# Rotary probabilities transposed whole, inverse roots by groups on GpSimd, and a memory read whose set-up and reductions are placed elsewhere

## The edit

In the rotary block the four 32-row transposes of a tile's probabilities become one transpose of all 128 rows on VectorE, and ScalarE copies the four diagonal blocks into place. The square root on ScalarE and the reciprocal on VectorE become one power of -0.5 on GpSimd, in groups of four tiles. The gather's ring grows from 4 to 6 buffers, and the loads of later weights start when 13 tiles have their rows. The lags move by one, TensorE runs a dozen filler matmuls first, and the clearing of two tiles goes from GpSimd to VectorE.

The set-up of the memory read moves into the causal mixture, in the place of filler matmuls. In the main loop the sums of squares and the gate logits swap their operands: the data were stationary and two or eight columns moved, and now a small matrix is stationary and the data move in four strips of 32 columns; VectorE transposes the result back. The gate softmax drops its own max subtraction, sum and scaling: ScalarE's exponential takes a bias and gives the sum, and the division is part of the last add.

```diff
+class InverseRoots:
+    def group(self, pool, g):
+        k, four = self.k, slice(4 * g, 4 * g + 4)
+        pool.wait_ge(self.stats_ready.sem, self.stats_ready.after(g + 1))
+        pool.tensor_scalar(k.rstd[:, four], k.mv[:, four, 1], EPS, None, ALU.add).then_inc(self.var_ready.sem, 1)
+        pool.wait_ge(self.var_ready.sem, self.var_ready.after(g + 1))
+        pool.tensor_tensor(k.rstd[:, four], k.rstd[:, four], k.half[:, 0:4], ALU.pow).then_inc(self.ready.sem, 1)
+class PowerNorm(GroupNorm):
+    def power(self, pool, g):
+        pool.wait_ge(self.var_ready.sem, self.var_ready.after(g + 1))
+        r = self.k.rstd[:, 4 * g:4 * g + 4]
+        pool.tensor_tensor(r, r, self.k.half[:, 0:4], ALU.pow).then_inc(self.ready.sem, 1)
...
 # rotary_attention
+                sp.wait_ge(rows_added.sem, rows_added.after(T - 4))
                 for tag in ("f1", "a2", "f2"):
                     k.fetch(sp, tag)
...
-                in_stages(k, (2, add_rows), (0, lambda t: take(t) if t >= 4 else None), (11, divide), (6, normalise), (8, rotate),
+                for t in range(6):
+                    take(t)
+                in_stages(k, (10, divide), (2, by_fours(lambda g: norm.power(pool, g))), (5, normalise), (7, rotate), (0, add_rows),
+                          (4, lambda t: take(t + 6) if t + 6 < T else None), (14, by_fours(lambda g: then.norm.power(pool, g))),
                           (18, lambda t: then.normalise(pool, t)))
...
+                keep_busy(k, pe, 3, 12)
...
+                def place(t):
+                    act.wait_ge(probs_turned.sem, probs_turned.after(t + 1))
+                    if t >= 2:
+                        act.wait_ge(pv_in.sem, pv_in.after(t - 1))
+                    for b in range(B):
+                        rows = slice(32 * b, 32 * b + 32)
+                        last = act.copy(PB[rows, t % 2, :, rows], PC[rows, t % 2, :, :])
+                    last.then_inc(probs_ready.sem, 1)
...
-                    for b in range(B):
-                        rows = slice(32 * b, 32 * b + 32)
-                        last = dve.transpose(PB[rows, t % 2, :, rows], SC[rows, t % 3, :, :])
-                    last.then_inc(probs_ready.sem, 1)
+                        dve.wait_ge(probs_ready.sem, probs_ready.after(t - 1))
+                    dve.transpose(PC[:, t % 2, :, :].rearrange("p h n -> p (h n)"), SC[:, t % 3, :, :].rearrange("p h n -> p (h n)")).then_inc(probs_turned.sem, 1)
...
 # the set-up of the memory read, now in the causal mixture
+class MemoryFold:
+    def square(self, act):
+        act.activation(self.squares[:, :, :], self.k.w["a2"]["m1"][:, :, 0, :], ACT.Square).then_inc(self.squared.sem, 1)
+    def lengths(self, dve):
+        dve.tensor_reduce(self.length[:, :], self.squares[:, :, :], AX.X, ALU.add).then_inc(self.length_ready.sem, 1)
+    def normalise(self, pool):
...
+        pool.tensor_tensor(self.length[:, :], self.length[:, :], self.k.half[:, 0:4], ALU.pow).then_inc(self.cleared.sem, 1)
...
+            pool.tensor_tensor(flat, flat, self.length[:, :].unsqueeze(2).broadcast_to([P, 4, P]), ALU.mult).then_inc(self.slots_ready.sem, 1)
...
+        pool.memset(self.xt[C:P, :, :], 1.0).then_inc(self.cleared.sem, 1)
+    def fold(self, pe):
+        for n in range(4):
+            bank = self.VALUES_BANKS[n // 2]
+            for c in range(NC):
+                pe.matmul(ps[:, bank, (n % 2) * D:(n % 2 + 1) * D], w["vt"][:, c, n, :], w["wout"][:, c, :], start=(c == 0), stop=(c == NC - 1))
+            for c in range(NC):
+                last = pe.matmul(ps[:, self.VALUES_BANKS[0], 2 * D + 16 * n:2 * D + 16 * n + 16], w["vt"][:, c, n, :], w["wgate"][:, c, n, :],
+                                 start=(c == 0), stop=(c == NC - 1))
+        last.then_inc(self.folded.sem, 1)
+        pe.wait_ge(self.slots_ready.sem, self.slots_ready.after(3))
+        for bank, name in zip(self.SLOTS_BANKS, ("m1", "m2")):
+            for g in range(4):
+                last = pe.transpose(ps[:, bank, g * P:(g + 1) * P], w[name][:, g, :, :].rearrange("p a d -> p (a d)"), k.ident[:, :])
+    def keep(self, act):
...
+            act.copy(self.VO[:, n, :], ps[:, self.VALUES_BANKS[n // 2], (n % 2) * D:(n % 2 + 1) * D])
...
 # causal_mixture
+                    if t == 1:
+                        pe.wait_ge(fold.kept.sem, fold.kept.after(1))
...
-                in_stages(k, (2, scores), (0, queries_and_keys), (1, lambda t: keep_busy(k, pe, 5, 4) if t == 0 else None), (6, project), (5, values))
+                in_stages(k, (2, scores), (0, queries_and_keys), (1, lambda t: fold.fold(pe) if t == 0 else None), (6, project), (5, values))
...
 # memory_read, TensorE
-            keep_busy(k, pe, 0, 4)
...
                 for g in range(NG):
-                    pe.matmul(ps[:, 3, 2 * g:2 * g + 2], SQ[:, t % 2, g, :], w["pair"][:, :], start=True, stop=True)
+                    for b in range(P // 32):
+                        rows = slice(32 * b, 32 * b + 32)
+                        pe.matmul(ps[rows, 3, 0:32], w["pick"][:, g, :], SQ[:, t % 2, g, rows], start=(g == 0), stop=(g == NG - 1))
...
                 for n in range(4):
-                    last = pe.matmul(ps[:, 5, 0:QH], ATT[:, t % 2, n, :], VG[:, n, :], start=(n == 0), stop=(n == 3))
+                    for b in range(P // 32):
+                        rows = slice(32 * b, 32 * b + 32)
+                        last = pe.matmul(ps[rows, 5, 0:32], VG[:, n, :], ATT[:, t % 2, n, rows], start=(n == 0), stop=(n == 3))
...
 # memory_read, VectorE
-                n2 = ps[:, 3, 0:QH].rearrange("p (g j) -> p j g", j=2)
-                dve.tensor_scalar(a.rearrange("p (j g) -> p j g", j=2), n2, 1e-24, None, ALU.max).then_inc(alpha_ready.sem, 1)
+                dve.transpose(lengths[:, t % 2, :], ps[:, 3, 0:32]).then_inc(alpha_ready.sem, 1)
                 dve.wait_ge(alpha_ready.sem, alpha_ready.after(t + 1))
+                link(dve.scalar_tensor_tensor(a, lengths[:, t % 2, 0:QH], 1e-24, inverse_rest[:, t, :], ALU.max, ALU.mult))
                 link(dve.reciprocal(a, a))
-                link(dve.tensor_tensor(a, a, one_minus_p[:, t, :], ALU.mult))
...
-                link(dve.tensor_tensor(gt[:, m, :], ps[:, 5, 0:QH], w["gb"][:, :], ALU.add))
-                link(dve.tensor_reduce(st[:, m:m + 1], gt[:, m, :], AX.X, ALU.max))
-                dve.tensor_scalar(gt[:, m, :], gt[:, m, :], st[:, m:m + 1], None, ALU.subtract).then_inc(logits_shifted.sem, 1)
+                dve.transpose(scores[:, m, :], ps[:, 5, 0:32]).then_inc(scores_turned.sem, 1)
...
+                link(dve.tensor_tensor(x, w["gb"][:, :], scores[:, m, 0:QH], ALU.subtract))
+                dve.tensor_reduce(lowest[:, m:m + 1], x, AX.X, ALU.min).then_inc(logits_shifted.sem, 1)
...
-                dve.tensor_tensor(H1[:, t, :], H1[:, t, :], ps[:, 7, 0:D], ALU.add).then_inc(mix_added.sem, 1)
+                dve.scalar_tensor_tensor(H1[:, t, :], ps[:, 7, 0:D], total[:, t % 4:t % 4 + 1], H1[:, t, :], ALU.mult, ALU.add).then_inc(mix_added.sem, 1)
```

More of the change, by code:

```diff
@@ L45 @@
 AHEAD = (11, 13, 15)
+RING_ROWS = 6
 class Count:
@@ L98, in __init__ @@
         self.ones = self.keep("ones", [P, P])
+        self.half = self.keep("minus_half", [P, T])
         self.stats, self.mv, self.rstd = self.keep("bn_stats", [P, T, 6]), self.keep("mean_var", [P, T, 2]), self.keep("rstd", [P, T])
@@ L873, in finished, with __init__ @@
             s.passed(T // 4)
+class InverseRoots:
+    def __init__(self, k, name):
+        self.k = k
+        self.stats_ready, self.var_ready, self.ready = k.landing(f"{name}_stats_ready"), k.landing(f"{name}_var_ready"), k.landing(f"{name}_rstd_ready")
+    def group(self, pool, g):
[4 more added lines that the diff above has]
+        pool.tensor_tensor(k.rstd[:, four], k.rstd[:, four], k.half[:, 0:4], ALU.pow).then_inc(self.ready.sem, 1)
+    def finished(self):
+        for s in (self.stats_ready, self.var_ready, self.ready):
+            s.passed(T // 4)
+class PowerNorm(GroupNorm):
[3 more added lines that the diff above has]
+        pool.tensor_tensor(r, r, self.k.half[:, 0:4], ALU.pow).then_inc(self.ready.sem, 1)
+    def finished(self):
+        for s in (self.var_ready, self.ready):
+            s.passed(T // 4)
 def by_fours(stage):
@@ L1092, in rotary_attention @@
         QK, QKT = sb("qk", [P, 2 * HEADS, HP]), sb("qk_t", [P, 2, 2 * HEADS, HP])
-        PB = sb("probs_blocks", [P, 2, HEADS, P])
-        V, SC = sb("v", [P, 5, HEADS, HP]), sb("scores", [P, 3, HEADS, 32])
+        PB, PC = sb("probs_blocks", [P, 2, HEADS, P]), sb("probs_t", [P, 2, HEADS, 32])
+        V, SC = sb("v", [P, 6, HEADS, HP]), sb("scores", [P, 3, HEADS, 32])
         top, total = sb("top", [P, HEADS]), sb("total", [P, 2, HEADS])
         OT = sb("o_t", [P, 2, 3, P])
-        norm = GroupNorm(k, "a")
-        taken = [k.landing(f"rows_taken{n}") for n in range(4)]
+        norm = PowerNorm(k, "a")
+        taken = [k.landing(f"rows_taken{n}") for n in range(RING_ROWS)]
```

(66 more changed lines are left out.)

169 lines of the change are left out of this document (100 added, 69 removed).

## The program it belongs to

```python
def _layernorm(x, axis=-1, eps=1e-05):
    return (x - mean(x)) / sqrt(var(x) + eps)
# layer 1, rotary attention: 12 heads of 16, over groups of 32 tokens
# softmax(rope(q) @ rope(k).T * 0.25) @ v, then a projection
# layer 1, causal mixture: 3 experts of 64, softmax attention with a convolved q
# layer 2, complex memory (8 heads, 64 slots, d = 32)
pr, pi = _normalize(pr, pi)                       # projections of the token
p = sigmoid(einsum('bhnk,hk->bhn', silu(...), pw2) + pb2) * 0.95
mr, mi = _normalize(m_real, m_imag)               # the slots
ov_re = pr @ mr + pi @ mi;  ov_im = pi @ mr - pr @ mi
raw = (1 - p)[..., None] * (ov_re ** 2 + ov_im ** 2) + p[..., None] / d
attn = raw / (raw.sum(-1, keepdims=True) + 1e-08)
out_h = einsum('bhns,hsD->bhnD', attn, values)
gates = softmax(concat(out_h) @ gate_w.T + gate_b, axis=-1)
attn_out = einsum('bhnD,bnh->bnD', out_h, gates) @ out_w.T + out_b
```

## The kernel as it stood

| what | value |
|---|---|
| time, median of 3 (lowest to highest) | 1217.07 us (1201.13 to 1265.81) |
| the profiled execution, time and span | 1199.45 us, 1197.7 us |
| busy over the span | PE 75%, DVE 62%, ACT 33%, POOL 22% |
| 395 to 440 us, first part of rotary | PE 30.71, DVE 30.54, ACT 12.14, POOL 31.31 us; clock 0.85 |
| 440 to 540 us, rest of rotary | PE 78.36, DVE 88.06, ACT 37.97, POOL 45.10 us; clock 0.91 |
| 575 to 653 us, causal mixture | PE 62.53, DVE 66.89, ACT 15.92, POOL 8.30 us; clock 0.83 |
| 690 to 790 us, memory read's main loop | PE 96.09, DVE 89.57, ACT 47.39, POOL 42.97 us; clock 0.99 |
| residual adds of the rotary block (L1301), x16 | first at 434.1 us, last at 533.3 us |
| gather of rows to landing | adds of the rows wait 12.3 us for it in all |

### One profiled run, no edit

The page is one execution under the profiler, slowest core; times in us unless marked ns, Lnnn a source line. Parts: engine busy times, 40 slices in busy tenths (PEclk is TensorE's granted clock), DMA queues, the critical chain, the costliest instruction groups (busy, mean ns, idle before and its releaser), DMA issues. The chain is left out here.

```text
span 1197.7 us, 25333 instructions; the slowest of 8 cores (1177.8 to 1197.7 us)
## 1 busy us (share of the span) xinstructions
PE 899.3 (75%) x10156; PEld 755.2 (63%) x10156; DVE 737.7 (62%) x2051; ACT 397.4 (33%) x908; POOL 266.7 (22%) x287
## 2 busy tenths in 40 slices
PE   5568868239994567877878899977597988964548
PEld 1346658139994355755665799966465878944537
DVE  3648866503343399975997399857658952127763
ACT  2347862112221233432221654423155333221012
POOL 1333442130003564440001044422302210000000
PEclk9689999559998698988995999978698986975558
DMA  8360000530004800000000000000000023000000
GB/s 216 77 213 4 4 3 31 194 119 21 21 21 124 261 19 3 2 2 1 1 1 1 1 2 2 1 1 1 1 1 1 1 106 158 1 1 4 5 0 7
DMA packets 23834, 48.80 MB, mean 41 GB/s; under 512 B 7665, under 2 KB 18982, under 8 KB 22918
## 3 DMA queue, kind: packets, MB, share of 16 engines
q1 hardware_dynamic: 22182, 44.04, 11.8%
q0 software_dynamic: 1536, 3.15, 0.8%
HBM read 40.10 MB, written 7.08 MB: 39 GB/s over the span
## 5 line engine op out<-in xcount | busy, mean ns | idle before, releaser
L592 PE MATMUL psum<-f_xt_slot,f_slot_w 128*128 128x128 f32 x552 | 67.3, 280 | 0.0
L592 PEld LDWEIGHTS psum<-f_xt_slot,f_slot_w 128*128 128x128 f32 x552 | 65.3, 197 | 0.5 <-ACT f_xt_slot L623 0.5
L658 DVE TENSOR_TENSOR f_y<-psum,f0b_w 128x192 f32<-128x192 f32 x23 | 8.2, 357 | 68.0 <-PE psum L604 68.0
L604 PE MATMUL psum<-f_slot_w,f_hidden 128*128 128x192 f32 x276 | 48.5, 326 | 0.0
L838 DVE BATCH_NORM_STATS2 bn_stats<-residual 128x6 f32<-128x192 f32 x100 | 35.8, 359 | 14.1 <-POOL residual L1128 11.1
L604 PEld LDWEIGHTS psum<-f_slot_w,f_hidden 128*128 128x128 f32 x276 | 44.4, 190 | 0.0
L346 PE MATMUL psum<-f_xt,f_w 128*128 128x256 f32 x168 | 43.8, 412 | 0.5 <-PEq L1028 0.5
L1122 POOL DMA_INDIRECT taken_rows<-routed_y,token_row x16 | 16.0, 1000 | 126.0 <-POOLq L552 123.3
L1368 PE MATMUL psum<-f_xt,f_wqk 128*128 128x128 f32 (+1 forms) x256 | 37.5, 298 | 3.9 <-DVE f_probs_blocks L1486 3.9
L1177 PE MATMUL psum<-a_w,a_xt 128*128 128x384 f32 (+1 forms) x128 | 40.2, 464 | 0.0
L645 DVE COPY f_slot_w<-f0a_w 128x1536 f32 x23 | 21.8, 954 | 29.5 <-PE psum L592 28.8
(11 more groups left out here) (516 smaller groups left out, 2552.1 us busy)
## 6 DMA issues: line engine op xcount, KB each, us to landing
f0a_w<-in_f0a_w SPq DMA_DIRECT2D x1, 6144.0 KB, 23.1
f0b_w<-in_f0b_w SPq DMA_DIRECT2D x1, 5376.0 KB, 19.3
f_w<-in_f_w SPq DMA_DIRECT2D x1, 4096.0 KB, 18.5
tok_x<-in_tok_x SPq DMA_DIRECT2D x4, 896.0 KB, 14.2
f2late_w<-in_f2late_w SPq DMA_DIRECT2D x1, 3072.0 KB, 11.6
routed_x<-tok_zeros SPq DMA_DIRECT2D x1, 2208.0 KB, 19.9
routed_y<-f_y SPq DMA_DIRECT2D x23, 96.0 KB, 1.6
a_w<-in_a_w SPq DMA_DIRECT2D x3, 576.0 KB, 5.3
```

Source lines behind the costliest of these rows:

```text
L592: last = pe.matmul(ps[:, 2 + 2 * (s % 2) + f // HALF, f % HALF * P:(f % HALF + 1) * P], w1s[:, s % RING, c, f * P:(f + 1) * P], XT[:, s % ...
L604: last = pe.matmul(ps[:, 6 + s % 2, 0:D], hid[:, s % 2, f * P:(f + 1) * P], w2s[:, s % RING, f, :], start=(f == 0), stop=(f == NF - 1))
```

## On the chip

Faster: a run takes 3.9% less time than it did.

The changed kernel takes 1162.45 us as a median (1160.43 to 1196.08), and its ratio to the kernel before is 0.9612, with a 95% interval of 0.9502 to 0.9722. Some executions of both kernels ran on a die with a lower granted clock (the median of all four of before is 1236.74 us); the ratio leaves these out. Two executions of the kernel before remain in it, 1201.13 and 1217.07 us, and their distance makes the interval wide. The profiled execution took 1160.43 us against 1199.45 before, with a span of 1158.5 us against 1197.7.

The account below looks back on a forecast made before the run. VectorE was taken to bound rotary and TensorE the memory read's main loop; 13 + 5 + 8 - 2 + 13 = 37 us off 1200 to 1205 us gave 1166 us, range 1140 to 1194 us, 8 times in 10.

Parts of the forecast that it names:

- Rotary, VectorE's transposes: In the rotary block, bounded by VectorE, one transpose for four saves 1.7 us a tile, giving back 13 us.
- Rotary, the start: At rotary's start, gathers not sharing queues with weight loads and no root on ScalarE give 5 us more.
- The set-up of the memory read: Before the memory read's first turn, set-up shrinks to some 3 us, 8 us less; causal mixture takes 2 us more.
- The memory read's loop: In the memory read's main loop, bounded by TensorE at 7.2 us a tile, 0.9 us a tile less gives 13 us.
- The rival: Memory-read strips cost TensorE over 1 us each; GpSimd and ScalarE's round sets rotary's period: 1200 us; within 2%, chance 0.19.

## Review

### Why the prediction was right

The prediction was 1166 us, with 1140 to 1194 us as the range and faster as the likely side; the kernel took 1162.45 us, at a ratio of 0.9612. The forecast of 37 us was off an undisturbed 1200 to 1205 us; the two profiled executions are 39.0 us apart. The main cause of the gain is not one thing. It is three parts, each on a stretch with a bound of its own. One transpose on VectorE in place of four gives 13.6 us in the rotary block. The memory read's set-up, moved into the causal mixture, gives 10.3 us and costs 2.8 there. The strips and the shorter gate chain give 10.1 us in the memory read's loop, together only.

**Rotary, VectorE's transposes: right.** The step was that VectorE bounds the block, loses 1.7 us a tile when four transposes become one, and that the period then falls to 5.8 us. The transposes went from 4 times 555 ns to one of 520 ns, and the 16 adds from 98.0 us first to last to 88.2, which is 5.9 us a tile. With the four transposes put back alone VectorE was busy for 54.3 of 60 us, the adds took 96.1 us and the kernel 1171.44 us, 9.0 more. The gain between the adds was 9.8 us where 13 were forecast, because the next point took some of it back.

**Rotary, the start: too small, and one reason was half of the story.** The forecast gave 5 us to quicker gathers of the routed experts' rows and to roots that are no longer on ScalarE. The stretch to the first add shrank by 10.7 us. Of that the transposes are 5.7, which the forecast counted only in the steady part. The later weight loads are worth 5.6 us there: with them put back to the head of the block the stretch was 47.5 us, not 41.9. In that kernel the gathers took 6.4 us to land in the median, not 2.8, and TensorE's granted clock from 395 to 405 us was 0.56, not 0.90 (core 0); how the 5.6 us divide was not tried. The forecast missed what the moved loads run into. They now fall in the middle of the block, where TensorE stood still twice, for 4.2 and 4.5 us on core 0, with nothing to wait for that the profile shows; with early loads the adds took 80.8 us, not 88.2. The move of the loads alone therefore gains nothing: the two stretches together take 128.3 us with early loads and 130.1 with late ones. Beside the transposes 6.9 of rotary's 20.5 us remain, and with the loads' loss of 1.8 us set against them 8.7 us lie with the ring of six, the power on GpSimd, the filler and the lags, which were not tried apart.

**The set-up of the memory read: right.** Forecast 8 us less, and 2 more in the causal mixture; measured 10.3 less and 2.8 more. With the set-up alone put back, the last causal add and the first turn were 12.5 us apart again, against 1.8, and the kernel took 1172.57 us, 10.1 more. The work fits in the causal mixture because GpSimd was busy there for 8.3 of 78 us before, and TensorE drops 3.7 us of filler matmuls for it.

**The memory read's loop: the direction right, the bound only half right.** The forecast called the loop TensorE's, at 96 of 100 busy us, and took 0.9 us a tile from it; it said in passing that VectorE loses about as much. TensorE lost 1.1 us a tile. Yet neither half is enough. With the strips alone left in and the gate chain back, TensorE idled for 10 of 70 us and the stretch took 140.7 us; with the gate chain's change alone left in, TensorE was busy for 70.0 of 70 and it took 141.3; before it was 141.6 and with both 131.5. With both put back it was 144.8. The two engines were within 10% of each other, so the gain belongs to the pair. It came to 10.1 us where 13 were forecast. The period fell by what was forecast, from 6.95 to 6.0 us a tile (the forecast had taken 7.2 for the first), but only in the full part of the pipeline, ten or eleven tiles; over all 16 adds it was 89.1 / 15 = 5.9 us before and 80.2 / 15 = 5.3 after, and the 13 us had counted some 14 tiles.

**The rival.** The way to no gain was strips that cost more than 1 us a tile and a rotary period set by the round through GpSimd and ScalarE. The strips took 0.46 us a tile. In rotary VectorE was busy for 9.55 of 10 us from 430 to 440 us, with adds 5.65 us apart, where the adds of the kernel before are 7.7 apart (core 0). So both conditions fell. Later in the block VectorE was no longer full, at 16.5 of 20 us from 460 to 480; what bounds it there was not tried.

Terms that were too large (13 and 13 for 9.8 and 10.1 us) and too small (5 and 8 for 10.7 and 10.3 us) met near the sum of 37 us. That the sum was better than its parts is luck.

### What to carry to other kernels

When two engines are both some nine tenths busy (96 and 90 of 100 us here), relieve both or expect little: here each of two edits alone left a stretch within 1 us of the 141.6 us of before, and the two together took 10 us from it. An engine's idle time is where a set-up belongs, and its new place costs only what waits for it. Loads that are moved out of the way of one transfer need a look at what they meet in their new place: here the move gained 5.6 us at the start and lost 7.4 in the middle.

### What the runs showed that was not expected

**GpSimd holds up a small VectorE instruction.** In the changed loop, core 0:

```profile
713.74 1.27 POOL L2430 TENSOR_TENSOR a_attn<-a_overlap 128x512 f32<-128x512 f32 x1 [2.30 <-ACT a_overlap L2548]
713.78 1.24 DVE L2607 SCALAR_TENSOR_TENSOR a_alpha<-a_lengths,a_inverse_rest 128x8 f32<-128x8 f32 x1
715.06 0.20 DVE L2608 RECIPROCAL a_alpha<-a_alpha 128x8 f32<-128x8 f32 x1
...
719.76 1.27 POOL L2430 TENSOR_TENSOR a_attn<-a_overlap 128x512 f32<-128x512 f32 x1 [2.31 <-ACT a_overlap L2548]
719.81 1.24 DVE L2607 SCALAR_TENSOR_TENSOR a_alpha<-a_lengths,a_inverse_rest 128x8 f32<-128x8 f32 x1
```

Eight columns take 1.24 us and end with GpSimd's sum each time. With the two narrow products put back to stationary data alone the instruction does not meet that sum. The same line then takes 167 ns, and the delay falls on another instruction of eight columns with two inputs in SBUF:

```profile
L2628 DVE TENSOR_TENSOR a_gates<-a_gb,a_gate_scores 128x8 f32<-128x8 f32 x10 | 11.0, 1098 | 0.3
...
L2603 DVE SCALAR_TENSOR_TENSOR a_alpha<-a_lengths,a_inverse_rest 128x8 f32<-128x8 f32 x10 | 1.7, 167 | 0.3
```

The kernel before had it too, on the subtraction of the max:

```profile
L2532 DVE TENSOR_SCALAR a_gates<-a_gates,a_gate_stat 128x8 f32<-128x8 f32 x11 | 7.4, 672 | 0.4
```

With the gate chain alone put back that instruction takes 232 ns, and an add of 128x512 grows instead, to 1548 ns from the 692 that it takes with the strips off. So 0.4 to 1 us a tile of VectorE's busy time in this loop is a wait in disguise, whichever instruction meets GpSimd. A reduction of 128x512, which reads one tile, runs beside GpSimd's other multiplication in the changed loop and takes its usual 0.69 us. The Trainium skill, page "GPSIMD Engine Reference", section Specifications, says that GpSimd's interfaces to SBUF are shared with VectorE and that VectorE instructions with two SBUF inputs contend for them. These traces agree for the two lines of eight columns and the add, which read two tiles in SBUF; the subtraction reads a tile and one value a row.

**TensorE can pause while weights load, and pays twice.** With the DMA engines at 336 GB/s, TensorE paused for 4.2 us in the middle of a run of matmuls without waits, and soon after for 4.5 us. With the later weights loaded early instead, the longest pause there was 1.3 us on that core. Full DMA engines alone do not do it: from 430 to 440 us they were as full, and TensorE was busy for 9.0 of 10 us. TensorE's granted clock was 1.00 from 430 to 440 us and 0.50, the lower of its two levels (1.2 GHz), from 452 to 456 us, right after the second pause; from 460 us on it was 1.00 (2.4 GHz) again. The eight instructions of one projection took 2.21 us at 436.5 us and 4.21 us at 452.0 us: the stall costs more than its own length.
